# Selective scan: decays in PSUM scanned in two halves, all C products on VectorE, a new order of B spreads and front steps

## The chip, the cores and the metric

The kernel runs on one core of a Trainium2 chip. The core has five engines with a queue each: TensorE (PE, matmuls), VectorE (DVE), ScalarE (ACT), GpSimd (POOL) and SyncE (SP, which only issues transfers here). Each takes its instructions in program order; semaphores order work between them. SBUF is the working memory; PSUM has eight banks of 512 float32 words for each of the 128 partitions. The metric is device time in microseconds of one execution of the whole program, as the median of several runs.

## The reference

The program is a stack of eight residual blocks on a [4, 512, 256] input: a gated delta rule, a mixture of experts, a selective scan, the experts again, a window attention, a second mixture, a causal attention and that mixture again. The change lies in the third block. Cut to what matters:

```python
A = -jnp.exp(A_log)                                  # [256, 16]
xp = jnp.einsum('bld,pd->blp', x, W_x)               # x is layer-normed, b=4, l=512, d=256
delta_p, B_proj, C_proj = xp[..., :64], xp[..., 64:80], xp[..., 80:]
delta = jax.nn.softplus(jnp.einsum('blr,dr->bld', delta_p, W_dt) + b_dt)
A_bar = jnp.exp(jnp.einsum('bld,dn->bldn', delta, A))
Bx = jnp.einsum('bld,bln->bldn', delta, B_proj) * x[..., None]
h = A_bar[:, t] * h + Bx[:, t]                       # for each step t, h is [b, d, n]
y[:, t] = jnp.einsum('bdn,bn->bd', h, C_proj[:, t])
out = y + x * D
```

## The kernel before

The block is `selective_scan`. Tokens lie along the free dimension, channels on the partitions; the 256 channels are two halves of 128 (`KD` = 2, each half `BANK` = 512 tokens long). Work is cut into 64 units `g`: four batches `b` of 512 tokens times 16 state indices `n`, with `b, n = divmod(g, 16)`. For each unit,

- TensorE spreads row n of B over all partitions by a matmul with a 0/1 matrix (`spread_b`, L1174, bank 0), and row n of C (`spread_c`, L1180, banks 1 and 2 in turn);
- ScalarE copies the B row to SBUF (`b_out`, L1257, four buffers) and makes the decays exp(a_n * delta), one instruction for each half (`decay_out`, L1271 and L1273), into a tile `decay` in SBUF with three buffers of 1024 words. The first word of the second half is a zero, written once, so that one scan over 1024 words starts anew there;
- GpSimd makes the drive, delta * x * B (`drive_out`, L1316, three buffers);
- VectorE scans: state = decay * state + drive over 1024 words (`scan`, L1353);
- the C product, state * C, into `read` (three buffers): on VectorE for three of four units (`read_out`, L1361, with C read from PSUM); for every fourth (`BY_POOL` = 4) on GpSimd (L1325), for which ScalarE copies the C row to SBUF (`c_out`, L1263);
- TensorE sums over n by two matmuls with the identity, which accumulate in two y banks (L1208). There are two pairs of y banks, banks 3 to 6, used by alternate batches (`y_bank`).

Each batch also has front steps, made during the batch ahead: `project` (L1155), `split` on ScalarE (L1231, L1235) and `rest` on VectorE (L1345), which split the projection into a high and a low part, `steps` (L1165), `sides` on ScalarE (L1244 to L1251: softplus from absolute value, relu, exponential and logarithm, with a table load for the logarithm and another for the exponentials after it), and `steps_out` on GpSimd (L1302, L1306: delta, and delta * x). At its end a batch has `y_out` on VectorE (L1370, adds D * x), `turn` on TensorE (L1190, transposes back) and `add` on VectorE (L1378, into the residual).

What sets the order is the order of the code in each engine's block, written out by hand: no scheduler moves anything. An engine stands at the first instruction whose semaphore wait isn't met, and all behind it stand too. In each unit TensorE waits for the C product, sums, spreads C two units ahead, then spreads B four units ahead. ScalarE copies B three units ahead, then makes the decay two units ahead. VectorE scans unit g, then makes the C product of unit g - 1.

Of the kernel before, what the change touches and what calls it, by code (L numbers as in the profile page):

```python
# [33 lines left out]
P = 128  # L34
# [1024 lines left out]
def selective_scan(nc, c, psum, x, normed, w):  # L1059
# [5 lines left out]
    BY_POOL = 4  # L1065
    with ExitStack() as st:
# [17 lines left out]
        c_row = sb("c_row", [P, BANK])  # L1084
        decay = sb("decay", [P, 3, WIDE])
# [5 lines left out]
        def weights(s, block):  # L1091
# [13 lines left out]
            def _(pool):  # L1105
# [3 lines left out]
                step(nc.gpsimd.memset(decay[:, :, BANK:BANK + 1], 0.0))  # L1109
# [13 lines left out]
        def y_bank(b, k):  # L1123
            return 3 + 2 * (b % 2) + k

        def dve_reads(g):
            return g // BY_POOL * (BY_POOL - 1) + min(g % BY_POOL + 1, BY_POOL - 1)

        def by_pool(g):
            return g % BY_POOL == BY_POOL - 1  # L1130

        def pool_reads(g):
            return (g + 1) // BY_POOL

# [3 lines left out]
        with signals(nc, "neg_ready xp_psum dt_ready high_ready both_ready pre_psum sides_ready exp_done log_done sum_ready "  # L1138
                         "delta_ready spread_b spread_c b_out c_out decay_ready drive_ready state_ready dve_read pool_read "
                         "summed y_ready turned added") as s, nc.Block() as block:  # L1140

            def wait_read(eng, g):
                if by_pool(g):
                    eng.wait_ge(s.pool_read, pool_reads(g))
                else:
                    eng.wait_ge(s.dve_read, dve_reads(g))

            @block.tensor
            def _(pe):
                def project(b):  # L1150

                    if b > 1:
                        pe.wait_ge(s.added, 2 * (b - 1))
                    for q in range(KD):
                        mm = nc.tensor.matmul(psum[:, y_bank(b, 0), :], wx[:, q, :],  # L1155
                                              normed_t[:, q, b * BANK:(b + 1) * BANK],
                                              start=(q == 0), stop=(q == KD - 1))
                    mm.then_inc(s.xp_psum, 1)

                def steps(b):  # L1160

                    pe.wait_ge(s.dt_ready, b + 1)
                    pe.wait_ge(s.both_ready, b + 1)
                    for k in range(KD):
                        mm = nc.tensor.matmul(psum[:, y_bank(b, k), :], wdt[:, k * P:(k + 1) * P], dt_in[:, :],  # L1165
                                              start=True, stop=True)
                    mm.then_inc(s.pre_psum, 1)

                def spread_b(g):
# [4 lines left out]
                    nc.tensor.matmul(psum[:, 0, :], pick[:, g % N, :], both[:, g // N % 2, :], start=True,  # L1174
# [2575 lines left out]
```

## Time and profile before

| | us |
|---|---|
| median of 3 runs | 4551.7 |
| lowest and highest | 4542.19, 4553.47 |
| the profiled execution, its own time | 4549.45 |
| its span | 4547.6 |
| busy over the whole span: TensorE, VectorE, ScalarE, GpSimd | 3674.5, 2612.6, 1542.7, 1006.0 |

Most of the program is other blocks, which the change leaves as they are. The page's 40 slices are 113.7 us each; the selective scan covers slices 20 to 23, in which GpSimd is at 5 to 7 tenths, where it has 1 in the first block, and the granted TensorE clock is at 7 and 8 tenths.

How to read the rows below: times are us from the span's start unless marked ns. In the timeline a row is start, duration, engine, line, operation, output and inputs, a count of merged instructions, and in brackets how long the engine stood idle ahead of it and who released it. A duration begins when the instruction is handed to its engine, so what it then stands still for is part of it.

### The profile page before, as it was taken

The page shows a single profiled execution, that of the slowest core. Times are in us where ns is not written, and L with a number is a line of the kernel's source. Part 1 is how long each engine was busy: PE and PEld are TensorE (multiplying, and loading weights), DVE is VectorE, ACT ScalarE, POOL GpSimd, SP SyncE. Part 2 cuts the span into 40 slices and gives each one's busy share as a digit, 9 for nine tenths or more (in the row PEclk, how much of TensorE's full clock was granted, in tenths as well). Part 3 has the DMA queues.
Part 4 walks back from the last instruction along what each step waited for, and adds up shares of the span by engine and source line. Part 5 has one row for each costly group of instructions (what it writes and reads, how often), then busy time and mean ns, then how long its engine had stood idle before and what let it go on. Part 6 is the DMA issues. An engine that isn't in the chain of part 4 may idle for free. (4 is left out here: it accounts for less than half of the span.)

```text
span 4547.6 us, 60155 instructions
## 1 busy us (share of the span) xinstructions
PE 3674.5 (81%) x23213; PEld 3124.0 (69%) x23246; DVE 2612.6 (57%) x4877; ACT 1542.7 (34%) x2830; POOL 1006.0 (22%) x714
## 2 busy tenths in 40 slices
PE   4888888888888888867456574786899969959998
PEld 3888888888888888855222264675788856648887
DVE  3666666666666666653666744343566655536665
ACT  2444444444444444432433332122111114421111
POOL 2111111111111111122676524002211020040110
PEclk7999999999999999988777787796899979969999
DMA  2000000000000000022000033751100033310000
GB/s 75 25 22 25 25 25 25 25 25 25 25 25 25 25 25 25 2 73 81 2 0 0 14 99 85 182 134 40 42 22 8 1 99 99 85 60 1 22 8 19
DMA packets 125466, 185.04 MB, mean 41 GB/s; under 512 B 47456, under 2 KB 93952, under 8 KB 121024
## 3 DMA queue, kind: packets, MB, share of 16 engines
q1 hardware_dynamic: 122112, 172.81, 12.9%
q0 software_dynamic: 3072, 8.39, 0.6%
q8 instruction: 187, 3.06, 0.3%
q14 instruction: 95, 0.78, 0.1%
HBM read 132.72 MB, written 47.14 MB: 40 GB/s over the span
## 5 line engine op out<-in xcount | busy, mean ns | idle before, releaser
L3469 DVE SCALAR_TENSOR_TENSOR conv<-psum,w_conv,conv 128x511 f32<-128x511 f32 (+2 forms) x576 | 424.8, 747 | 170.9 <-ACT conv L3370 157.3
L974 ACT ACTIVATE silu<-psum 128x512 f32<-128x512 f32 x192 | 114.8, 598 | 764.1 <-PE psum L911 764.1
L3610 DVE COPY_PREDICATED inv_t<-below_t,psum 128x512 f32<-128x512 int8 x192 | 140.3, 731 | 306.2 <-PE psum L3313 305.2
L1208 PE MATMUL psum<-read,ident 128*128 128x512 f32 x256 | 179.3, 839 | 162.8 <-DVE read L1361 103.6
L1044 DVE TENSOR_TENSOR product<-silu,psum 128x512 f32<-128x512 f32 x192 | 131.8, 687 | 310.6 <-ACT silu L974 309.2
L1353 DVE TENSOR_TENSOR_SCAN state<-decay,drive 128x1024 f32<-128x1024 f32 x64 | 213.7, 3344 | 94.4 <-ACT decay L1273 87.6
L933 PE MATMUL psum<-downh,hiddenl 128*128 128x256 f32 x768 | 221.7, 289 | 25.0 <-DVE x L1034 16.4
L3370 ACT ACTIVATE conv<-psum,w_conv 128x512 f32<-128x512 f32 x192 | 130.9, 683 | 323.2 <-PE psum L3193 323.1
L1208 PEld LDWEIGHTS psum<-read,ident 128*128 128x128 f32 x256 | 60.2, 255 | 238.4 <-DVE read L1361 119.8
L1316 POOL TENSOR_TENSOR drive<-delta_x,b_row 128x1024 f32<-128x1024 f32 x64 | 199.6, 3125 | 91.9 <-ACT b_row L1257 91.6
L933 PE MATMUL psum<-downh,hiddenh 128*128 128x256 f32 x768 | 219.9, 286 | 0.0
L3306 PE MATMUL psum<-inv_t,lower 128*128 128x128 f32 x1536 | 219.8, 290 | 0.0
L933 PE MATMUL psum<-downl,hiddenh 128*128 128x256 f32 x768 | 219.7, 286 | 0.0
L3306 PEld LDWEIGHTS psum<-inv_t,lower 128*128 128x128 f32 x1536 | 205.1, 208 | 0.0
L3193 PE MATMUL psum<-tokensh,w_qkvl 128*128 128x512 f32 x384 | 171.4, 446 | 28.7 <-DVE conv L3469 16.5
L3300 PE MATMUL psum<-ident,inv_t 128*128 128x128 f32 x768 | 129.2, 296 | 80.0 <-POOL inv_t L3165 80.0
L3216 PEld LDWEIGHTS psum<-ones,square 128*128 128x128 f32 x1024 | 151.0, 229 | 60.9 <-ACT square L3380 56.6
L3216 PE MATMUL psum<-ones,square 128*128 128x1 f32 x1024 | 147.3, 274 | 55.2 <-ACT square L3380 55.2
L3180 POOL TENSOR_TENSOR state<-state,gates 128x512 f32<-128x512 f32 x48 | 50.4, 1051 | 634.3 <-PE psum L3330 634.3
L3436 ACT ACTIVATE inv_m<-psum 128x512 f32<-128x512 f32 x192 | 114.0, 594 | 199.9 <-PE psum L3300 199.9
L3313 PE MATMUL psum<-half,inv_m 128*128 128x128 f32 x1536 | 179.4, 275 | 0.0
L3165 POOL COPY inv_t<-square 32x512 f32<-32x512 f32 x32 | 43.0, 1344 | 614.8 <-DVE square L3594 613.9
(570 smaller groups left out, 10201.5 us busy)
## 6 DMA issues: line engine op xcount, KB each, us to landing
log_rows<-L_attn_a_rows SPq DMA_DIRECT2D x16, 1024.0 KB, 4.9
normed<-L_attn_a_rows SPq DMA_DIRECT2D x16, 1024.0 KB, 4.7
ks<-L_attn_a_stack_k SPq DMA_DIRECT2D x32, 448.0 KB, 7.2
raw<-L_ffn_experts SPq DMA_DIRECT2D x16, 768.0 KB, 4.4
L_attn_a_stack_k<-flat_k SPq DMA_DIRECT2D x24, 392.0 KB, 5.3
qs<-L_attn_a_stack_q SPq DMA_DIRECT2D x32, 280.0 KB, 5.8
qs<-L_attn_b_stack_q SPq DMA_DIRECT2D x32, 256.0 KB, 4.5
ks<-L_attn_b_stack_k SPq DMA_DIRECT2D x32, 256.0 KB, 4.8
```

Source lines behind the costliest of these rows:

```text
L933: mm = nc.tensor.matmul(psum[:, 6 + k // 2, (k % 2) * D:(k % 2 + 1) * D], hidden[a][:, u % 2, k * P:(k + 1) * P], down_p[r][:, g % 2, t * ...
L1044: step(nc.vector.tensor_tensor(now, silu[:, u % 2, :], psum[:, 2 + u % 2, :], ALU.mult))
L1208: mm = nc.tensor.matmul(psum[:, y_bank(b, k), :], c.ident[:, :], read[:, g % 3, k * BANK:(k + 1) * BANK], start=(n == 0), stop=(n == N - 1))
L1316: nc.gpsimd.tensor_tensor(pair(drive[:, g % 3, :]), pair(delta_x[:, b % 2, :]), b_row[:, g % 4:g % 4 + 1, :].to_broadcast([P, KD, BANK]), ...
L1353: nc.vector.tensor_tensor_scan(state[:, g % 3, :], decay[:, g % 3, :], drive[:, g % 3, :], 0.0, ALU.mult, ALU.add).then_inc(s.state_ready, 1)
L3193: mm = nc.tensor.matmul(out, parts[a][:, q, :], tokens[e][:, q, moving], start=(q == 0 and n == 0), stop=(q == KD - 1 and n == 2))
L3216: mm = nc.tensor.matmul(sums(a * TILES + b * BT + t, 1), square[:, a, t * P:(t + 1) * P], c.ones[:, 0:1], start=True, stop=True)
L3306: mm = nc.tensor.matmul(psum[:, 2 * g, b * P:(b + 1) * P], lower[:, g, b, :], inv_t[:, g, b, :], start=True, stop=True)
L3313: mm = nc.tensor.matmul(psum[:, 2 * g + 1, b * P:(b + 1) * P], inv[:, g, b, :], half[:, g, b, :], start=True, stop=True)
L3370: nc.scalar.activation(conv[:, h % 2, u, :], psum[:, 4 + u % 2, :], ACT.Copy, scale=w_conv[:, u % 3, TAPS - 1:TAPS]).then_inc(s.tap_done, 1)
L3469: ins = nc.vector.scalar_tensor_tensor(out=conv[:, h % 2, u, back:SEQ], in0=psum[:, 4 + u % 2, 0:SEQ - back], scalar=w_conv[:, u % 3, TAPS ...
L3610: nc.vector.copy_predicated(inv_t[:, g, :, :], below_t[:, n:n + 1, :].to_broadcast([P, BATCH, P]), psum[:, 2 * g + 1, :].rearrange(bank4, ...
```

## The change

- The tile `decay` goes. `decay_out(g, k)` writes each half of the decays to a PSUM bank of its own (banks 5 and 6), and `scan` becomes two scans of 512 words, each with its decay from PSUM and its drive from SBUF. Each bank holds one decay: decay (g + 1, k) waits until scan (g, k) has read its bank.
- All C products run on VectorE; the copies of C on ScalarE (`c_out`) and the products on GpSimd go.
- In TensorE's loop `spread_b(g + 4)` stands ahead of the wait for the C product of unit g. In ScalarE's loop the two decays of the next unit stand ahead of the B copy.
- One pair of y banks (3 and 4) instead of two; so the first sums of a batch wait for the y products of the batch ahead, which move one place earlier on VectorE (ahead of a C product, in unit 1).
- All front steps, and the transposes at the end, use one bank (7, `FRONT`) in turn. `steps` becomes `step_sizes(b, 0)` and `(b, 1)`, `sides` is cut in four, `turn` and `add` in two, `steps_out` in two, and they are placed at other units n.

On TensorE, in the loop, at units 0 to 2 of the first batch (`read,ident` are the sums, L1208 before and L1193 now; `both,pick` are the spreads, of C at L1180 and L1161, of B at L1174 and L1155; L1136 is the projection). Before:

```order
L1208 MATMUL psum<-read,ident 128x512 x2
L1180 MATMUL psum<-both,pick 128x512
L1174 MATMUL psum<-both,pick 128x512
L1208 MATMUL psum<-read,ident 128x512 x2
L1180 MATMUL psum<-both,pick 128x512
L1174 MATMUL psum<-both,pick 128x512
```

Now:

```order
L1155 MATMUL psum<-both,pick 128x512 x3
L1193 MATMUL psum<-read,ident 128x512 x2
L1161 MATMUL psum<-both,pick 128x512
L1136 MATMUL psum<-normed_t,wx 128x512 x2
L1155 MATMUL psum<-both,pick 128x512
L1193 MATMUL psum<-read,ident 128x512 x2
L1161 MATMUL psum<-both,pick 128x512
```

The B spread has moved from behind the sums of its turn to ahead of them, and the projection of the next batch from unit 6 to unit 0.

On ScalarE, where the logarithm for the next batch stands (L1241, at unit 9 now; `psum<-delta,a_neg` are the decays; the two rows of `mag<-mag` are exponential and logarithm). Now:

```order
L1255 ACTIVATE psum<-delta,a_neg 128x512 x2
L1247 ACTIVATE b_row<-psum 128x512
L1237 ACTIVATE mag<-mag 128x1024
L1255 ACTIVATE psum<-delta,a_neg 128x512 x2
L1247 ACTIVATE b_row<-psum 128x512
L1241 ACT_TABLE_LOAD
L1241 ACTIVATE mag<-mag 128x1024
L1255 ACT_TABLE_LOAD
L1255 ACTIVATE psum<-delta,a_neg 128x512 x2
```

Before, the B copy stood ahead of the decays, and there were two pairs of decays ahead of the loop:

```order
L1257 ACTIVATE b_row<-psum 128x512
L1271 ACTIVATE decay<-delta,a_neg 128x512
L1273 ACTIVATE decay<-delta,a_neg 128x511
L1263 ACTIVATE c_row<-psum 128x512
L1257 ACTIVATE b_row<-psum 128x512
L1271 ACTIVATE decay<-delta,a_neg 128x512
```

The decays have moved ahead of the B copy, the copy of C is gone, and a unit with the logarithm has both table loads between its decays and those of the next.

The diff, cut to its core:

```diff
...
     UNITS = BATCH * N
-    BY_POOL = 4
+    B_BANK, C_BANK, Y_BANK, DECAY_BANK, FRONT = 0, 1, 3, 5, 7
...
-        c_row = sb("c_row", [P, BANK])
-        decay = sb("decay", [P, 3, WIDE])
...
                 def project(b):
...
-                    if b > 1:
-                        pe.wait_ge(s.added, 2 * (b - 1))
+                    if b > 2:
+                        pe.wait_ge(s.added, 2 * (b - 2))
+                    if b > 0:
+                        pe.wait_ge(s.sides_ready, KD * b)
...
+                def step_sizes(b, k):
+
+                    if k == 0:
+                        pe.wait_ge(s.dt_ready, b + 1)
+                        pe.wait_ge(s.both_ready, b + 1)
+                    else:
+                        pe.wait_ge(s.sides_ready, KD * b + 1)
+                    nc.tensor.matmul(psum[:, FRONT, :], wdt[:, k * P:(k + 1) * P], dt_in[:, :], start=True, stop=True)\
+                        .then_inc(s.pre_psum, 1)
...
+                def turn(b, j):
+                    if j == 0:
+                        pe.wait_ge(s.y_ready, KD * (b + 1))
+                        if b + 1 < BATCH:
+                            pe.wait_ge(s.sides_ready, KD * (b + 2))
+                    else:
+                        pe.wait_ge(s.added, 2 * b + 1)
+                    for i in (2 * j, 2 * j + 1):
                         for k in range(KD):
...
+                    mm.then_inc(s.turned, 1)
...
                 for g in range(UNITS):
                     b, n = divmod(g, N)
-                    wait_read(pe, g)
-                    if n == 0:
-                        pe.wait_ge(s.sides_ready, b + 1)
+                    if g + 4 < UNITS:
+                        spread_b(g + 4)
+                    if n == 0 and b > 0:
+                        pe.wait_ge(s.y_ready, KD * b)
+                    pe.wait_ge(s.read_ready, g + 1)
                     for k in range(KD):
-                        mm = nc.tensor.matmul(psum[:, y_bank(b, k), :], c.ident[:, :],
+                        mm = nc.tensor.matmul(psum[:, Y_BANK + k, :], c.ident[:, :],
                                               read[:, g % 3, k * BANK:(k + 1) * BANK], start=(n == 0), stop=(n == N - 1))
                     mm.then_inc(s.summed, 1)
                     if g + 2 < UNITS:
                         spread_c(g + 2)
-                    if g + 4 < UNITS:
-                        spread_b(g + 4)
-                    if n == 3 and b > 0:
-                        turn(b - 1)
-                    if n == 6 and b + 1 < BATCH:
-                        project(b + 1)
-                    if n == 8 and b + 1 < BATCH:
-                        steps(b + 1)
-                turn(BATCH - 1)
+                    if b + 1 < BATCH:
+                        if n == 0:
+                            project(b + 1)
+                        if n == 2:
+                            step_sizes(b + 1, 0)
+                        if n == 4:
+                            step_sizes(b + 1, 1)
+                    if b > 0 and n == 8:
+                        turn(b - 1, 0)
+                    if b > 0 and n == 10:
+                        turn(b - 1, 1)
+                turn(BATCH - 1, 0)
+                turn(BATCH - 1, 1)
...
+                def sides(b, k):
+
+                    act.wait_ge(s.pre_psum, KD * b + k + 1)
+                    if b > 0 and k == 0:
...
+                    now = slice(k * BANK, (k + 1) * BANK)
+                    nc.scalar.activation(mag[:, now], psum[:, FRONT, :], ACT.Abs, bias=b_dt[:, k:k + 1])
+                    nc.scalar.activation(above[:, now], psum[:, FRONT, :], ACT.Relu, bias=b_dt[:, k:k + 1])\
+                        .then_inc(s.sides_ready, 1)
...
+                def mag_exp(b):
+                    act.wait_ge(s.sides_ready, KD * (b + 1))
                     nc.scalar.activation(mag[:, :], mag[:, :], ACT.Exp, scale=-1.0).then_inc(s.exp_done, 1)
+
+                def mag_log(b):
                     act.wait_ge(s.exp_done, b + 1)
                     nc.scalar.activation(mag[:, :], mag[:, :], ACT.Ln, bias=1.0).then_inc(s.log_done, 1)
...
+                def decay_out(g, k):
                     b, n = divmod(g, N)
-                    if n == 0:
+                    if n == 0 and k == 0:
                         act.wait_ge(s.sum_ready, b + 1)
-                    if g >= 3:
-                        act.wait_ge(s.state_ready, g - 2)
-                    nc.scalar.activation(decay[:, g % 3, 0:BANK], delta[:, b % 2, 0:BANK], ACT.Exp,
-                                         scale=a_neg[:, 0, n:n + 1])
-                    nc.scalar.activation(decay[:, g % 3, BANK + 1:WIDE], delta[:, b % 2, BANK + 1:WIDE], ACT.Exp,
-                                         scale=a_neg[:, 1, n:n + 1]).then_inc(s.decay_ready, 1)
+                    if g >= 1:
+                        act.wait_ge(s.scanned, KD * (g - 1) + k + 1)
+                    nc.scalar.activation(psum[:, DECAY_BANK + k, :], delta[:, b % 2, k * BANK:(k + 1) * BANK], ACT.Exp,
+                                         scale=a_neg[:, k, n:n + 1]).then_inc(s.decay_ready, 1)
...
                 for g in range(UNITS):
                     b, n = divmod(g, N)
-                    if by_pool(g):
-                        c_out(g)
+                    if g + 1 < UNITS:
+                        decay_out(g + 1, 0)
+                        decay_out(g + 1, 1)
                     if g + 3 < UNITS:
                         b_out(g + 3)
-                    if g + 2 < UNITS:
-                        decay_out(g + 2)
-                    if n == 7 and b + 1 < BATCH:
-                        split(b + 1)
-                    if n == 9 and b + 1 < BATCH:
-                        sides(b + 1)
+                    if b + 1 < BATCH:
+                        if n == 3:
+                            split(b + 1)
+                        if n == 5:
+                            sides(b + 1, 0)
+                        if n == 7:
+                            sides(b + 1, 1)
+                        if n == 8:
+                            mag_exp(b + 1)
+                        if n == 9:
+                            mag_log(b + 1)
...
-                def read_out(g):
-                    pool.wait_ge(s.c_out, pool_reads(g))
-                    pool.wait_ge(s.state_ready, g + 1)
-                    if g >= 3:
-                        pool.wait_ge(s.summed, g - 2)
-                    nc.gpsimd.tensor_tensor(pair(read[:, g % 3, :]), pair(state[:, g % 3, :]),
-                                            c_row[:, None, :].to_broadcast([P, KD, BANK]), ALU.mult)\
-                        .then_inc(s.pool_read, 1)
-
...
                     if n == 10 and b + 1 < BATCH:
-                        steps_out(b + 1)
+                        sum_out(b + 1)
+                    if n == 12 and b + 1 < BATCH:
+                        delta_out(b + 1)
...
                 def scan(g):
-                    dve.wait_ge(s.decay_ready, g + 1)
                     dve.wait_ge(s.drive_ready, g + 1)
                     if g >= 3:
-                        wait_read(dve, g - 3)
-                    nc.vector.tensor_tensor_scan(state[:, g % 3, :], decay[:, g % 3, :], drive[:, g % 3, :],
-                                                 0.0, ALU.mult, ALU.add).then_inc(s.state_ready, 1)
+                        dve.wait_ge(s.read_ready, g - 2)
+                    for k in range(KD):
+                        dve.wait_ge(s.decay_ready, KD * g + k + 1)
+                        now = slice(k * BANK, (k + 1) * BANK)
+                        ins = nc.vector.tensor_tensor_scan(state[:, g % 3, now], psum[:, DECAY_BANK + k, :],
+                                                           drive[:, g % 3, now], 0.0, ALU.mult, ALU.add)
+                        ins.then_inc(s.scanned, 1)
...
                 rest(0)
                 for g in range(UNITS):
                     b, n = divmod(g, N)
                     scan(g)
-                    if g > 0 and not by_pool(g - 1):
+                    if n == 1 and b > 0:
+                        y_out(b - 1)
+                    if g > 0:
                         read_out(g - 1)
-                    if n == 2 and b > 0:
-                        y_out(b - 1)
-                    if n == 4 and b > 0:
-                        add(b - 1)
-                    if n == 8 and b + 1 < BATCH:
+                    if n == 3 and b + 1 < BATCH:
                         rest(b + 1)
+                    if b > 0 and n == 10:
+                        add(b - 1, 0)
+                    if b > 0 and n == 12:
+                        add(b - 1, 1)
+                read_out(UNITS - 1)
                 y_out(BATCH - 1)
-                add(BATCH - 1)
+                for j in range(2):
+                    add(BATCH - 1, j)
...
```

## Rows read from the trace of the kernel before

**Rows 1.** Windows, the stage: length, busy us (count) by engine, granted clock, DMA.

```profile
2180.00:2594.00 414.00, 238.62 (x447) 103.93 (x446) 278.82 (x133) 157.47 (x252) 278.48 (x88) 0.76 0.00 0
```

**Rows 2.** Groups by line, 2160 to 2600: busy us, mean ns, idle before, releasers.

```profile
L1353 DVE TENSOR_TENSOR_SCAN state<-decay,drive 128x1024 f32<-128x1024 f32 x64 | 213.7, 3344 | 94.4 <-ACT decay L1273 87.6 <-POOL drive L1316 6.7
L1316 POOL TENSOR_TENSOR drive<-delta_x,b_row 128x1024 f32<-128x1024 f32 x64 | 199.6, 3125 | 91.9 <-ACT b_row L1257 91.6 <-issue 0.2
...
L1271 ACT ACTIVATE decay<-delta,a_neg 128x512 f32<-128x512 f32 x64 | 45.6, 713 | 0.0
...
L1257 ACT ACTIVATE b_row<-psum 128x512 f32<-128x512 f32 x64 | 38.1, 595 | 232.1 <-PE psum L1174 232.1
...
L1251 ACT ACT_TABLE_LOAD x4 | 5.1, 1283 | 0.1
...
L1251 ACT ACTIVATE mag<-mag 128x1024 f32<-128x1024 f32 x4 | 4.2, 1057 | 0.0
```

**Rows 3.** Waits, 2160 to 2600, by engine: us in total, times, longest.

```profile
DVE state L1353 <- ACT decay L1273: 87.6, 28, 15.4
DVE x L1378 <- PE psum L1190: 22.0, 4, 7.7
...
ACT b_row L1257 <- PE psum L1174: 232.1, 56, 12.8
...
PE psum L1208 <- DVE read L1361: 103.6, 32, 13.0
PE psum L1208 <- POOL read L1325: 59.2, 14, 10.5
```

**Rows 4.** Timeline of VectorE and GpSimd, 2247 to 2256.

```profile
2247.25 2.34 POOL L1316 TENSOR_TENSOR drive<-delta_x,b_row 128x1024 f32<-128x1024 f32 x1
...
2247.69 4.06 DVE L1353 TENSOR_TENSOR_SCAN state<-decay,drive 128x1024 f32<-128x1024 f32 x1
...
2250.50 3.39 POOL L1316 TENSOR_TENSOR drive<-delta_x,b_row 128x1024 f32<-128x1024 f32 x1 [0.91 <-ACT b_row L1257]
...
2251.78 1.22 DVE L1361 TENSOR_TENSOR read<-state,psum 128x1024 f32<-128x1024 f32 x1
2252.91 3.12 DVE L1353 TENSOR_TENSOR_SCAN state<-decay,drive 128x1024 f32<-128x1024 f32 x1
```

**Rows 5.** Timeline of VectorE, a scan with nothing beside it.

```profile
2331.42 2.28 DVE L1353 TENSOR_TENSOR_SCAN state<-decay,drive 128x1024 f32<-128x1024 f32 x1
2333.62 1.19 DVE L1361 TENSOR_TENSOR read<-state,psum 128x1024 f32<-128x1024 f32 x1
```

**Rows 6.** Timeline of VectorE and GpSimd, two residual adds beside a drive.

```profile
2425.47 1.29 DVE L1378 TENSOR_TENSOR x<-psum,x 128x512 f32<-128x512 f32 x2 [6.79 <-PE psum L1190]
2425.64 2.35 POOL L1316 TENSOR_TENSOR drive<-delta_x,b_row 128x1024 f32<-128x1024 f32 x1 [2.50 <-ACT b_row L1257]
```

**Rows 7.** Single lines on VectorE: ns least/median/most, first and last start.

```profile
L1361 DVE TENSOR_TENSOR read<-state,psum x48: 1186/1189/1222, 2208.0 to 2582.6; 128x1024 f32<-128x1024 f32 x48
...
L1378 DVE TENSOR_TENSOR x<-psum,x x8: 680/686/693, 2326.1 to 2591.3; 128x512 f32<-128x512 f32 x8
...
L707 DVE TENSOR_TENSOR workl<-product,workh x16: 691/692/3784, 2016.9 to 2763.9; 128x512 fp32r<-128x512 f32 x16
```

**Rows 8.** Timeline of TensorE: sums (four records to a unit) at both clocks.

```profile
2363.95 1.98 PE L1208 MATMUL psum<-read,ident 128*128 128x512 f32 x4 [2.09 <-DVE read L1361]
...
2461.40 3.78 PE L1208 MATMUL psum<-read,ident 128*128 128x512 f32 x4
...
2465.83 1.92 PE L1208 MATMUL psum<-read,ident 128*128 128x512 f32 x4
```

**Rows 9.** Timeline of VectorE: the first scan, and the end of the stage.

```profile
2199.30 8.62 DVE L1353 TENSOR_TENSOR_SCAN state<-decay,drive 128x1024 f32<-128x1024 f32 x2 [15.41 <-ACT decay L1273]
...
2588.59 1.41 DVE L1370 SCALAR_TENSOR_TENSOR y_t<-normed_t,d_col,psum 128x512 f32<-128x512 f32 x2 [4.76 <-PE psum L1208]
2590.74 1.29 DVE L1378 TENSOR_TENSOR x<-psum,x 128x512 f32<-128x512 f32 x2 [0.75 <-PE psum L1190]
```

More of the change, by code:

```diff
@@ L1108, in _ @@
                 step(nc.gpsimd.memset(both[0:R, :, :].bitcast(F32), 0.0))
-                step(nc.gpsimd.memset(decay[:, :, BANK:BANK + 1], 0.0))
                 for part in range(2):
@@ L1173, in spread_b @@
                         pe.wait_ge(s.both_ready, g // N + 1)
-                    nc.tensor.matmul(psum[:, 0, :], pick[:, g % N, :], both[:, g // N % 2, :], start=True,
+                    nc.tensor.matmul(psum[:, B_BANK, :], pick[:, g % N, :], both[:, g // N % 2, :], start=True,
                                      stop=True).then_inc(s.spread_b, 1)
@@ L1178, in spread_c @@
                     if g >= 2:
-                        wait_read(pe, g - 2)
-                    nc.tensor.matmul(psum[:, 1 + g % 2, :], pick[:, N + g % N, :], both[:, g // N % 2, :],
+                        pe.wait_ge(s.read_ready, g - 1)
+                    nc.tensor.matmul(psum[:, C_BANK + g % 2, :], pick[:, N + g % N, :], both[:, g // N % 2, :],
                                      start=True, stop=True).then_inc(s.spread_c, 1)
-                def turn(b):
-                    pe.wait_ge(s.y_ready, KD * (b + 1))
-                    if b > 0:
-                        pe.wait_ge(s.added, 2 * b)
-                    for i in range(BT):
-                        bank = 7 if i < 2 else y_bank(b, 0)
+                def turn(b, j):
[6 more added lines that the diff above has]
+                    for i in (2 * j, 2 * j + 1):
                         for k in range(KD):
-                            mm = nc.tensor.transpose(psum[:, bank, (i % 2) * D + k * P:(i % 2) * D + (k + 1) * P],
+                            mm = nc.tensor.transpose(psum[:, FRONT, (i % 2) * D + k * P:(i % 2) * D + (k + 1) * P],
                                                      y_t[:, k, i * P:(i + 1) * P], c.ident[:, :])
-                        if i % 2 == 1:
-                            mm.then_inc(s.turned, 1)
+                    mm.then_inc(s.turned, 1)
                 project(0)
-                steps(0)
+                step_sizes(0, 0)
+                step_sizes(0, 1)
                 for g in range(3):
@@ L1361, in read_out @@
                     nc.vector.tensor_tensor(pair(read[:, g % 3, :]), pair(state[:, g % 3, :]),
[L1362 to L1363 removed]
+                                            psum[:, C_BANK + g % 2:C_BANK + g % 2 + 1, :].to_broadcast([P, KD, BANK]),
+                                            ALU.mult).then_inc(s.read_ready, 1)
                 def y_out(b):
```

89 lines of the change are left out of this document (25 added, 64 removed).

## The prediction

> **What bounds the kernel now.** I read the windows first, to find the stage: the change touches only the selective scan, which runs from 2180 to 2594 us of the span. There VectorE is busy for 279 of 414 us, GpSimd for as many, TensorE for 239 at a mean granted clock of 0.76 [rows 1]. No engine is full, so the groups by line come next. The reader is to see that one scan of 1024 steps takes 3344 ns in the mean [rows 2], while one that nothing disturbs takes 2.28, and 2.20 from its start to the next instruction's [rows 5]. The timeline shows where the rest goes [rows 4]: the drive product on GpSimd runs from 2247.25 to 2249.59; the scan that begins at 2247.69 ends 2.16 us after that product's end; the next product, begun at 2250.50, ends 2.14 us after that scan's end; the next scan ends 2.14 after that. The two take turns: when they meet, each stands still until the other is done. Over 64 scans this is 64 x (3.34 - 2.28) = 68 us. The C product in between (2251.78, one SBUF and one PSUM input) takes its usual 1.22 beside the same GpSimd product.
>
> The waits come last. VectorE waits 87.6 us for decays, 15.4 of it ahead of the first scan [rows 3, 9]. ScalarE is not slow: it waits 232 us for the B row, and the next decay stands behind that copy in its queue. The B row is late because its spread stands behind the sums in TensorE's queue, and these wait 103.6 us for VectorE's C products and 59.2 for GpSimd's [rows 3]. So the loop of waits runs through all four engines, and GpSimd's C product, every fourth, is its slowest link. The residual adds wait another 22.0 us for the transposes.
>
> From the first scan (2199.30) to the end of the last add (2592.03) the stage takes 392.7 us [rows 9]. That is what the change can move.
>
> **The change part by part.** I build VectorE's time anew, since I find it to be what ends last, and then check each other engine against it.
>
> *Scan.* A unit has two scans of 512 steps, each with its decay in PSUM and its drive in SBUF. No row shows a scan with an input in PSUM, nor one of 512. The whole one costs 2.20 [rows 5]; if none of this is fixed, half is 1.10. Products of VectorE give the other end: one of 512 takes 686 ns, one of 1024 takes 1189 [rows 7], so 2 x 0.686 - 1.189 = 0.18 us is fixed, and half a scan is (2.20 - 0.18) / 2 + 0.18 = 1.19. I take 1.15, the middle. That PSUM costs nothing more I take from products of 512: 686 ns with an input in PSUM, 692 with both in SBUF [rows 7].
>
> The Trainium skill speaks against this: "VectorE: DVE Perf Modes", section "The TRN2 errata", lists 120 fixed cycles for an input from PSUM against 58 from SBUF. By it each half would cost an estimated 62 / 0.96 = 65 ns more, all 128 of them 8 us. The sum would give 4412 for 4404. The rows of products do not show that difference.
>
> *The turns.* With one input in PSUM a scan reads SBUF once. The nearest operation is the residual add, with the same inputs: two of them took 1.29 us, 0.65 each, beside a drive product of 2.35, and neither was longer than alone [rows 6, 7]. All 48 C products, also with one input in SBUF, lie between 1186 and 1222 ns although GpSimd was busy two thirds of the time [rows 1, 7]. So I let the 68 us go. What would come instead is a rival.
>
> *C products.* The 16 on GpSimd move to VectorE, which then does 64 at 1.11 (2252.91 - 2251.78 = 1.13 at most [rows 4]; 1189 ns recorded less the 0.08 by which a scan's record exceeds its start-to-start [rows 5]). GpSimd is left with 64 drives of 2.35 and eight sums; the copies of C on ScalarE go.
>
> A unit is then 2 x 1.15 + 1.11 = 3.41 us on VectorE; 64 make 218.2.
>
> *Does anything else need more than 3.41?* GpSimd: 2.35 [rows 6]. ScalarE: two decays at 0.71 and a B row at 0.6, 2.0 [rows 2]. TensorE: at the lower clock a unit took 2465.83 - 2461.40 = 4.43 us, at the full clock half of that, 2.2 [rows 8]. [...] At the lower clock it would be busy without a break, which is what it did before each rise. So I take the full clock.
>
> *The new waits.* Each decay bank holds one decay, so a decay waits for the scan that read it. Queued behind it on ScalarE are the second decay and the B row. After the end of scan half k VectorE has 1.15 + 1.11 us of other work before it needs that half again; the decay takes 0.71. Covered by 1.5 us. If that cover is gone, the difference is paid in each unit. The B spread on TensorE now waits for ScalarE's copy two units ahead of the sum behind it; that copy comes a whole unit earlier than the C product which the sum waits for, so it costs nothing.
>
> *Three batch changes.* The two y products now run before the sums of the next batch may begin, because there is one pair of y banks: 1.4 us of VectorE [rows 9], and about 1.0 when TensorE, late by this and by the projection, holds up a B row. Adds: 1.3, with no wait, since the transposes are issued two units ahead. The low-part subtraction: 0.7, and 0.8 of wait, because ScalarE does a decay, a B row and the high-part copy (0.7 + 0.6 + 0.6) while VectorE has a C product of 1.11. Logarithm: ScalarE does a decay, a B row, a table load of 1.28, the logarithm of 1.06, a load again and a decay [rows 2], 5.6 in all, where VectorE has 1.11 + 2.30 + 1.11 = 4.5 of cover; 1.1 of wait. Sum 6.3, three times 18.9. Most of it was there before in other form.
>
> *Front and end.* The step sizes of the first batch go through one bank, so the second matmul waits for ScalarE's two reads of the first: 0.9 (half a us to 1.5). After the last C product: the rest of one sum and another, 2.7; y 1.4; two transposes and adds in turn, 2.6; hand-overs 0.3: 7.0.
>
> New stage: 0.9 + 218.2 + 18.9 + 7.0 = 245.0 us, against 392.7. Gain 147.7. The profiled execution took 4549.45, which would become 4401.8; it lies 2.3 below the median of the runs, so the forecast for the median is 4551.7 - 147.7 = **4404**.
>
> **The rivals.**
>
> *A, a wait in each unit.* Something in the ring of semaphores costs VectorE half a microsecond per unit: 32 us, 4436. For it: the ring is tight for a B row, which is ready only about half a us before ScalarE reaches it. Against: two further us of cover behind that.
>
> *B, the turns remain.* If a scan with one input in SBUF still excludes GpSimd, a unit is 2.30 + 2.35 = 4.65, with the C product beside the drive: 64 x 1.24 = 79 more, 4483. Against: the adds beside a drive.
>
> *C, TensorE stays at the lower clock.* 4.43 per unit, 64 x 1.02 = 65 more, 4469. For it: the clock fell often in this stage. Against: after 2.09 idle it was still full.
>
> *D, slower than before.* A scan that reads PSUM may need more cycles per step, since its result feeds the next step. The stage is longer than before when 64 x (2s + 1.11) + 26.8 exceeds 392.7, that is when a half takes s above 2.30 us, twice my 1.15. At 2.6 the time would be 64 x 6.31 + 26.8 = 430.6, 38 over before: 4590. Against: products of 512 with PSUM are no slower. For it: nothing but that no row shows such a scan.
>
> **How the numbers follow.** The forecast (4389 to 4424, by a half scan of 1.10 to 1.19, and 18 to 42 us in place of the 26.8 of front, batch changes and end) gets 0.76, A 0.11, B 0.05, C 0.04, D 0.04. The range 4389 to 4442 holds the forecast and some 0.06 of A; just under 2 in 10 stay out, nearly all above. A measurement of this kernel can tell about 0.3%, 14 us, from no change. All but D are faster: 0.96. Of D a quarter, a half near 2.3 us, would be no change: 0.01; slower 0.03.
>
> **What would show it.** Scans at about 1.2 us recorded, with little spread, and drives at 2.35: if either is stretched, B. VectorE above 90% busy over a stage of some 245 us: if it waits for decays in every unit, A; if its waits end with TensorE and the granted clock stays below 0.8, C. A median scan above 2.3: D. Three short waits for decays of about 1 us, one to a batch, behind the logarithm's table loads. The forecast is wrong by its largest term if a half scan is not 1.10 to 1.19: each 0.1 us is 12.8 us.

## The result, and the profile after

| | before, us | after, us |
|---|---|---|
| median of the runs (four each) | 4547.3 | 4405.7 |
| lowest and highest | 4542.19, 4553.47 | 4403.45, 4419.95 |
| the profiled execution | 4549.45 | 4419.95 |
| its span | 4547.6 | 4418.4 |
| the stage, first scan to end of last add | 392.7 | 243.1 |
| first scan at | 2199.30 | 2203.61 |
| end of the last add to end of span | 1955.6 | 1971.7 |

The ratio of after to before is 0.969 (95% interval 0.967 to 0.971): 142 us less, 4405.7 against the 4404 predicted. The stage gave up 149.6 us. In the profiled pair the span fell by only 129.2, since the first scan came 4.3 us later and the work behind the stage took 16.1 more. That work is the same code in both. The window attention, the second block behind the scan, accounts for that: from its first normalization to the next block's it took 389.9 us at a granted clock of 0.74, against 372.5 at 0.78 in before. In a second execution of after (x0 below) that stretch took 364.3 at 0.81. So below I compare stages, and totals only over several runs.

The window of the stage in after (length, busy us and count of TensorE, its weight loads, VectorE, ScalarE, GpSimd, then granted clock and DMA), to be laid beside [rows 1]:

```profile
2200.00:2448.00 248.00, 182.36 (x435) 79.94 (x435) 228.30 (x211) 144.76 (x220) 165.82 (x71) 0.93 0.00 0
```

VectorE is busy 92% of the time, where it had 67, and the granted clock is 0.93, where it was 0.76. The groups by line, 2150 to 2470 (busy us, mean ns of one | idle ahead, and what ended it), beside [rows 2]:

```profile
L1309 POOL TENSOR_TENSOR drive<-delta_x,b_row 128x1024 f32<-128x1024 f32 x64 | 150.7, 2364 | 64.8 <-ACT b_row L1247 64.7
L1340 DVE TENSOR_TENSOR_SCAN state<-psum,drive 128x512 f32<-128x512 f32 x128 | 149.0, 1204 | 20.4 <-POOL drive L1309 17.7 <-ACT psum L1255 2.6
...
L1255 ACT ACTIVATE psum<-delta,a_neg 128x512 f32<-128x512 f32 x128 | 87.8, 691 | 72.5 <-DVE state L1340 71.8
L1349 DVE TENSOR_TENSOR read<-state,psum 128x1024 f32<-128x1024 f32 x64 | 76.3, 1193 | 0.0
L1247 ACT ACTIVATE b_row<-psum 128x512 f32<-128x512 f32 x64 | 37.4, 584 | 19.1 <-PE psum L1155 18.8
```

A drive takes 2364 ns in the mean, where it took 3125, and a half scan 1204; all 128 half scans lie between 1193 and 1225, all 64 drives between 2343 and 2385. ScalarE's wait for the B row fell from 232 us to 19; it now waits for VectorE's scans, as an engine does that is ahead of the one that sets the pace. All but 2.6 us of the scans' idle time is the wait ahead of the first one. VectorE's waits, 2150 to 2470 (us in total, times, longest), beside [rows 3]; `both` waiting for `both` is the low-part subtraction, which needs ScalarE's copy of the high part:

```profile
DVE state L1340 <- POOL drive L1309: 17.7, 1, 17.7
DVE both L1330 <- ACT both L1220: 11.3, 4, 4.5
...
DVE y_t L1358 <- PE psum L1193: 2.7, 1, 2.7
DVE state L1340 <- ACT psum L1255: 2.6, 3, 1.3
DVE x L1365 <- PE psum L1173: 2.6, 3, 1.1
```

The 72 us of waits for decays inside the stage are three, 2.6 in sum. The timeline of VectorE shows a unit, the two kinds of wait at a batch change, and the end, beside [rows 4, 9]:

```profile
2203.61 4.64 DVE L1340 TENSOR_TENSOR_SCAN state<-psum,drive 128x512 f32<-128x512 f32 x4 [17.69 <-POOL drive L1309]
...
2209.28 2.33 DVE L1340 TENSOR_TENSOR_SCAN state<-psum,drive 128x512 f32<-128x512 f32 x2
2211.53 1.19 DVE L1349 TENSOR_TENSOR read<-state,psum 128x1024 f32<-128x1024 f32 x1
2212.64 2.33 DVE L1340 TENSOR_TENSOR_SCAN state<-psum,drive 128x512 f32<-128x512 f32 x2
...
2219.18 0.70 DVE L1330 TENSOR_TENSOR both<-psum,both 32x512 fp32r<-32x512 f32 x1 [3.10 <-ACT both L1220]
...
2244.79 2.34 DVE L1340 TENSOR_TENSOR_SCAN state<-psum,drive 128x512 f32<-128x512 f32 x2 [1.27 <-ACT psum L1255]
...
2442.44 1.40 DVE L1358 SCALAR_TENSOR_TENSOR y_t<-normed_t,d_col,psum 128x512 f32<-128x512 f32 x2 [2.66 <-PE psum L1193]
...
2446.03 0.69 DVE L1365 TENSOR_TENSOR x<-psum,x 128x512 f32<-128x512 f32 x1 [0.75 <-PE psum L1173]
```

From start to start, two half scans take 2211.53 - 2209.28 = 2.25 us and the C product 1.11: a unit is 3.36.

### The profile page after: what moved, and what is told of

It reads as the page before. It is cut to its first block and busy times, and to the rows that moved or that the text cites. A ratio compares the mean times of both kernels' runs of the same rounds, so it can differ in the third digit from the quotient of the medians.

```text
span 4418.4 us, 60218 instructions
## 1 busy us (share of the span) xinstructions
PE 3647.0 (83%) x23246; PEld 3114.4 (70%) x23246; DVE 2561.1 (58%) x4957; ACT 1540.3 (35%) x2814; POOL 897.4 (20%) x697
## 3 DMA queue, kind: packets, MB, share of 16 engines
q1 hardware_dynamic: 122112, 172.81, 13.4%
## 5 line engine op out<-in xcount | busy, mean ns | idle before, releaser
L1193 PE MATMUL psum<-read,ident 128*128 128x512 f32 x256 | 135.0, 653 | 54.2 <-DVE read L1349 54.2
L933 PEld LDWEIGHTS psum<-downh,hiddenl 128*128 128x128 f32 x768 | 148.5, 193 | 43.7 <-issue 33.7
L3303 PEld LDWEIGHTS psum<-half,inv_m 128*128 128x128 f32 x1536 | 175.4, 192 | 0.0
L1309 POOL TENSOR_TENSOR drive<-delta_x,b_row 128x1024 f32<-128x1024 f32 x64 | 150.7, 2364 | 64.8 <-ACT b_row L1247 64.7
```

Of the source, the lines that this page charges most:

```text
L933: mm = nc.tensor.matmul(psum[:, 6 + k // 2, (k % 2) * D:(k % 2 + 1) * D], hidden[a][:, u % 2, k * P:(k + 1) * P], down_p[r][:, g % 2, t * ...
L1193: mm = nc.tensor.matmul(psum[:, Y_BANK + k, :], c.ident[:, :], read[:, g % 3, k * BANK:(k + 1) * BANK], start=(n == 0), stop=(n == N - 1))
L1309: nc.gpsimd.tensor_tensor(pair(drive[:, g % 3, :]), pair(delta_x[:, b % 2, :]), b_row[:, g % 4:g % 4 + 1, :].to_broadcast([P, KD, BANK]), ...
L3303: mm = nc.tensor.matmul(psum[:, 2 * g + 1, b * P:(b + 1) * P], inv[:, g, b, :], half[:, g, b, :], start=True, stop=True)
```

## The experiments

Two theories could explain the gain. The *turns* theory: the scans no longer exclude GpSimd, because their decays come from PSUM. The *order* theory: the waits for decays go, because B is spread ahead of the wait for the C product and GpSimd's C product leaves the ring. The prediction had priced the turns at 68 us and given the rest mostly to the order. Four kernels separate them: two undo one part in after, two do one part alone in before. Each of these four was one execution (before took 4557.89 beside them), so its stage is what counts. After's own stage lies between 242.8 and 245.4 us in three executions; before's was taken from one.

**The changed kernel again (x0_after),** as the measure for the others:

> The kernel after once more, on the chip and in the rounds of the next three, so that they can be set against it. Total 4403 to 4420 as before, stage 243.

Stage 242.8 us, as expected; total 4402.46, half a microsecond under the range; ratio 0.969 (0.966 to 0.973). Its waits for the high part (one of the four lies ahead of the first scan) and for decays:

```profile
DVE both L1330 <- ACT both L1220: 10.2, 4, 3.8
...
DVE state L1340 <- ACT psum L1255: 2.6, 3, 1.3
```

**Decays back in SBUF (x1_decay_sbuf).** All of the change but the place of the decays; still halves, still the new order.

```diff
+decay = sb("decay", [P, KD, BANK])
-nc.scalar.activation(psum[:, DECAY_BANK + k, :], delta[...], ACT.Exp, ...
+nc.scalar.activation(decay[:, k, :], delta[...], ACT.Exp, ...
-nc.vector.tensor_tensor_scan(state[...], psum[:, DECAY_BANK + k, :], ...
+nc.vector.tensor_tensor_scan(state[...], decay[:, k, :], ...
```

> The kernel after, with the two decay halves written to SBUF in place of PSUM; the order, the waits and the halves stay. The stage (first scan to the end of the last residual add) took 243 us with PSUM. Theory of the turns: scans have two SBUF inputs again and exclude GpSimd, so 128 half scans of 1.12, 64 drives of 2.33 and 6 sums of 2.35 lie one after the other, 306 us at the least; stage 313 to 335, drives and scans recorded well above 2.35 and 1.2. Rival, the order: with decays in time the turns are hidden by VectorE's C products; stage 250 to 270.

Stage 360.0 us, total 4526.51. That is above what either theory said: with the rest of the change in place, PSUM is worth 360.0 - 243.1 = 117 us, not 68. The groups by line:

```profile
L1341 DVE TENSOR_TENSOR_SCAN state<-decay,drive 128x512 f32<-128x512 f32 x128 | 272.4, 2167 | 16.8 <-POOL drive L1310 16.7
...
L1310 POOL TENSOR_TENSOR drive<-delta_x,b_row 128x1024 f32<-128x1024 f32 x64 | 187.9, 2941 | 137.2 <-ACT b_row L1248 137.1
```

And the timeline of VectorE, GpSimd and ScalarE in a usual unit, then of VectorE and GpSimd at a batch change:

```profile
2238.40 1.19 DVE L1350 TENSOR_TENSOR read<-state,psum 128x1024 f32<-128x1024 f32 x1
2238.51 0.72 ACT L1256 ACTIVATE decay<-delta,a_neg 128x512 f32<-128x512 f32 x1 [2.52 <-DVE state L1341]
2239.14 0.58 ACT L1248 ACTIVATE b_row<-psum 128x512 f32<-128x512 f32 x1
2239.51 4.45 DVE L1341 TENSOR_TENSOR_SCAN state<-decay,drive 128x512 f32<-128x512 f32 x2
2239.79 3.09 POOL L1310 TENSOR_TENSOR drive<-delta_x,b_row 128x1024 f32<-128x1024 f32 x1 [2.40 <-ACT b_row L1248]
...
2243.89 1.19 DVE L1350 TENSOR_TENSOR read<-state,psum 128x1024 f32<-128x1024 f32 x1
...
2301.92 1.21 DVE L1350 TENSOR_TENSOR read<-state,psum 128x1024 f32<-128x1024 f32 x1
2302.01 2.35 POOL L1310 TENSOR_TENSOR drive<-delta_x,b_row 128x1024 f32<-128x1024 f32 x1 [2.40 <-ACT b_row L1248]
2303.05 3.51 DVE L1341 TENSOR_TENSOR_SCAN state<-decay,drive 128x512 f32<-128x512 f32 x2
...
2307.60 2.33 DVE L1341 TENSOR_TENSOR_SCAN state<-decay,drive 128x512 f32<-128x512 f32 x2
...
2309.85 1.19 DVE L1350 TENSOR_TENSOR read<-state,psum 128x1024 f32<-128x1024 f32 x1
```

VectorE's scans wait for nothing after the first (16.7 us ahead of it), and yet a half scan takes 2167 ns: (2167 - 1204) x 128 = 123 us of standing still, recorded as work. The pair at 2303.05 shows it: it lasts 3.51 us instead of 2.33, and the drive beside it, begun before, runs until 2304.36. The C product at 2301.92, with C from PSUM, takes its usual 1.21 beside the same drive. An undisturbed pair, in the last two rows, takes 2309.85 - 2307.60 = 2.25 us: exactly as with the decays in PSUM. So PSUM makes no scan faster; it takes away the exclusion.

The usual unit shows why the exclusion costs so much here. The second decay of a unit waits for the scan half that reads its buffer, the B copy stands behind that decay, and the drive waits for the B copy. So the drive starts 1.39 us after the C product (2238.40 to 2239.79), when the C product, 1.11, is over and the next scan has begun: it stretches to 3.09 us, the pair of scans to 4.45, and the unit lasts 2243.89 - 2238.40 = 5.49 us, against 3.36. Of the 64 drives 41 start 1.28 to 1.45 us after a C product. x1 keeps one buffer for each half, as the PSUM banks do; before had three for the whole decay. What more buffers in SBUF would do under the new order was not tried, so the 117 us are the price of SBUF in this order and with one buffer.

The Trainium skill, "SBUF — State Buffer", section "SBUF: two separate sides", states such a lock, held for a whole instruction, between a VectorE operation with two SBUF inputs and a GpSimd operation that reads SBUF. After (1204 ns) and x1 (2167) agree with it.

**B spread back behind the sums (x2_spread_late).** All of the change but that order.

```diff
 for g in range(UNITS):
-    if g + 4 < UNITS:
-        spread_b(g + 4)
 ...
     if g + 2 < UNITS:
         spread_c(g + 2)
+    if g + 4 < UNITS:
+        spread_b(g + 4)
```

> The kernel after, with the B spread moved back behind the sums of its turn on TensorE; ScalarE's order stays (decays ahead of the B copy). Theory of the turns: the order is the smaller part; the B copy blocks ScalarE until about 4.1 us after a scan, the next decay is ready at 4.8 where VectorE wants it at 4.5: 0.3 per unit, stage 245 to 265. Rival, the order: the B spread behind the sums was what made decays late, so they are late again in every unit; stage 290 or more.

Stage 292.3 us, total 4435.87. That is in the rival's range, though decays come late 30 times in 64 units and not in every one: the order of the B spread is worth 292.3 - 243.1 = 49 us. The group of the scans:

```profile
L1340 DVE TENSOR_TENSOR_SCAN state<-psum,drive 128x512 f32<-128x512 f32 x128 | 149.4, 1209 | 58.0 <-ACT psum L1255 41.2 <-POOL drive L1309 16.7
```

Two waits of the loop, 2199 to 2493:

```profile
ACT b_row L1247 <- PE psum L1155: 131.5, 57, 5.2
...
DVE state L1340 <- ACT psum L1255: 41.2, 30, 4.0
```

And a window inside the stage, its columns those of the window of after:

```profile
2205.00:2435.00 230.00, 154.56 (x335) 68.29 (x336) 176.79 (x161) 111.64 (x175) 128.66 (x55) 0.86 0.00 0
```

The scans are not stretched (1209 ns). The waits for decays are back, 41.2 us for 2.6, behind a B row that waits 131.5 us for its spread; they are 39 of the 49 us. The granted clock also fell, from 0.93 to 0.86, and what part of the 49 goes through slower sums was not separated. Nor was ScalarE's new order (decays ahead of the B copy) tried alone.

**One part alone in before.** First all C products on VectorE (x5_before_dve_c):

```diff
 def dve_reads(g):
-    return g // BY_POOL * (BY_POOL - 1) + min(g % BY_POOL + 1, BY_POOL - 1)
+    return g + 1
 def by_pool(g):
-    return g % BY_POOL == BY_POOL - 1
+    return False
 ...
+read_out(UNITS - 1)
```

> The kernel before, with all 64 C products on VectorE and none on GpSimd; decays stay in SBUF and the order stays. Stage before 392.7. Theory of the turns: 16 GpSimd products of 2.33 leave the sequence of scans and GpSimd's work, which falls from 341 to 304 us, and VectorE gains 18 of products: stage 340 to 365. Rival, the ring: GpSimd's product is its slowest link, so without it 59 us of TensorE's wait and as much of the decays' go: stage 320 to 335.

Then only the spread moved ahead of the wait (x6_before_spread):

```diff
 for g in range(UNITS):
+    if g + 4 < UNITS:
+        spread_b(g + 4)
     wait_read(pe, g)
 ...
-    if g + 4 < UNITS:
-        spread_b(g + 4)
```

> The kernel before, with the B spread moved ahead of the wait for the C product on TensorE and nothing else. Theory of the turns: scans (64 x 2.20), drives (64 x 2.33), GpSimd products (16 x 2.33) and sums exclude each other, 341 us that no order shortens: stage 350 to 385. Rival, the ring: the 72 us for which VectorE waits for decays go: stage 310 to 325.

x5: 366.9 us (total 4530.99). x6: 356.5 (4520.72). The order theory had 320 to 335 and 310 to 325. Neither kernel comes near that; the turns theory's 340 to 365 is missed by 2 for x5, and its 350 to 385 holds for x6. The groups by line, of x5:

```profile
L1353 DVE TENSOR_TENSOR_SCAN state<-decay,drive 128x1024 f32<-128x1024 f32 x64 | 209.6, 3276 | 70.4 <-ACT decay L1273 66.9 <-issue 3.4
```

and of x6:

```profile
L1353 DVE TENSOR_TENSOR_SCAN state<-decay,drive 128x1024 f32<-128x1024 f32 x64 | 233.3, 3653 | 53.8 <-ACT decay L1273 40.3 <-issue 6.8 <-POOL drive L1316 6.7
L1316 POOL TENSOR_TENSOR drive<-delta_x,b_row 128x1024 f32<-128x1024 f32 x64 | 229.2, 3603 | 20.4 <-ACT b_row L1257 11.2 <-DVE state L1353 9.1
```

In x5 the waits for decays fall by 20.7 us, to 66.9 from the 87.6 of [rows 3]. That is most of what x5 gained, but far from the 59 expected of the ring's slowest link: GpSimd's C product held up a part of the ring only. In x6 they are halved, to 40.3, but the scans grow from 3344 to 3653 ns and the drives from 3125 to 3603. GpSimd waits for its B row 11.2 us in place of the 91.6 of [rows 2], so it meets the scans more often, and part of what the waits gave up comes back as stretched instructions. Put together:

| kernel | decays in | B spread | C products | stage, us |
|---|---|---|---|---|
| before | SBUF | behind | 3 of 4 on VectorE | 392.7 |
| x5 | SBUF | behind | VectorE | 366.9 |
| x6 | SBUF | ahead | 3 of 4 on VectorE | 356.5 |
| x1 | SBUF | ahead | VectorE | 360.0 |
| x2 | PSUM | behind | VectorE | 292.3 |
| x3 (below) | PSUM | ahead | 3 of 4 on VectorE | 238.6 |
| after | PSUM | ahead | VectorE | 243.1 |

(x1, x2 and x3 have after's front steps, batch changes and order on ScalarE, and one buffer for a decay; x5 and x6 have those of before, and three.) The parts don't add. With the decays in SBUF everything else that the change does takes 33 us off; with it done, PSUM takes off another 117. The order of the B spread is worth 36 with the decays in SBUF and 49 with them in PSUM.

**Is the C products' move needed? (x3_pool_c)** After with the C products of n = 1, 5, 9 and 13 on GpSimd, and the copies of C on ScalarE for these.

```diff
+def by_pool(g):
+    return g % 4 == 1
 ...
+def c_out(g):            # ScalarE, behind b_out(g + 3)
+    act.wait_ge(s.spread_c, g + 1)
+    nc.scalar.activation(c_row[:, :], psum[:, C_BANK + g % 2, :], ACT.Copy)...
 ...
+def pool_out(g):         # GpSimd, behind drive_out(g + 2)
+    nc.gpsimd.tensor_tensor(pair(read[:, g % 3, :]), pair(state[:, g % 3, :]),
+                            c_row[:, None, :].to_broadcast([P, KD, BANK]), ALU.mult)...
```

> The kernel after, with every fourth C product (n = 1, 5, 9, 13) back on GpSimd and its C row copied by ScalarE. Theory of the turns: a scan with one input in SBUF leaves GpSimd alone, so GpSimd's products cost VectorE nothing and VectorE is rid of 16 x 1.11 = 18 us: stage 226 to 232, GpSimd at 2.35 an operation. Rival, the ring: a product on GpSimd is the slowest link whatever the scan reads, TensorE's sums wait for it again and the decays and spreads behind them: stage 243 to 260.

Stage 238.6 us, total 4406.3 (ratio 0.969, 0.965 to 0.973), so no different from x0's 4402.5. Groups by line:

```profile
L1372 DVE TENSOR_TENSOR_SCAN state<-psum,drive 128x512 f32<-128x512 f32 x128 | 148.4, 1207 | 28.4 <-POOL drive L1330 17.6 <-ACT psum L1274 10.7
...
L1339 POOL TENSOR_TENSOR read<-state,c_row 128x1024 f32<-128x1024 f32 x16 | 37.8, 2363 | 16.6 <-ACT c_row L1266 16.6
```

VectorE's waits:

```profile
DVE both L1362 <- ACT both L1233: 13.4, 4, 3.8
...
DVE state L1372 <- ACT psum L1274: 10.7, 6, 2.9
```

Neither expectation holds. No turns came back (scans 1207, GpSimd's product 2363), and VectorE was spared 16 x 1.11 = 17.8 us. But the waits for decays grew from 2.6 to 10.7 and those for the high part from 10.2 to 13.4; with these 11.3 us the gain should be 6.5, and it is 4.2. So the move to VectorE is not needed for the gain.

**The batch change one unit later (x4_rest_later).** The first step-size matmul at n = 3 instead of 2, `rest` at n = 4 instead of 3.

```diff
-if n == 2:
+if n == 3:
     step_sizes(b + 1, 0)
 ...
-if n == 3 and b + 1 < BATCH:
+if n == 4 and b + 1 < BATCH:
     rest(b + 1)
```

> The kernel after, with the low-part subtraction on VectorE one unit later (n = 4) and the first step-size matmul one unit later (n = 3). The three waits for the high part (3.10, 1.04 and 2.71 us in the profile of after) should go: stage 236 to 238. Rival: what is behind is late anyway, ScalarE's step sizes then hold up the decays: stage 242 to 245.

Stage 238.4 us, just above the 236 to 238 expected, total 4401.14 (0.969, 0.965 to 0.972). The waits for the high part inside the loop are gone (only the one ahead of the first scan is left); those for decays rise by 2.3 us:

```profile
DVE both L1330 <- ACT both L1220: 4.3, 1, 4.3
...
DVE state L1340 <- ACT psum L1255: 4.9, 6, 1.3
```

**Both (x7_both),** and once more in five executions beside after itself (x9_both_again, x8_after_again); no other edits than the two above.

> Both of the last two edits. If both hold and are independent: stage 219 to 226, total some 20 us under the kernel after, 4380 to 4390. If GpSimd, which then has 64 x 2.36 + 16 x 2.35 + 6 x 2.35 = 203 us of work in the loop, gets in the way at the batch changes: 228 to 234.

> The changed kernel as it is, in five rounds, as the measure for the kernel that runs beside it: stage 242 to 244 us, total 4400 to 4407.

> The changed kernel with every fourth C product of the pairs back on GpSimd and the step sizes and the rest of the next batch one state later, in five rounds. If the 13 us by which its stage was shorter reach the total, it ends 9 to 15 us ahead of the changed kernel on this chip (ratio to the kernel before about 0.966 against 0.969); if what follows the scan gives them back, the two end within 3 us of each other.

| | stage, us | median, us | lowest, highest | ratio to before |
|---|---|---|---|---|
| x0, after | 242.8 | 4402.5 | 4392.6, 4413.1 | 0.969 (0.966 to 0.973) |
| x7, both edits | 229.9 | 4393.3 | 4377.9, 4398.0 | 0.965 (0.962 to 0.969) |
| x8, after | 245.4 | 4396.1 | 4391.8, 4403.7 | 0.967 (0.965 to 0.968) |
| x9, both edits | 232.4 | 4387.6 | 4378.3, 4396.6 | 0.964 (0.962 to 0.967) |

x7 ends in the range of its second case, but not for the reason given there: once the scans have begun, VectorE waits 0.9 us for drives in x7, and 10.7 for decays. x8 missed both of its ranges, the stage by 1.4 us above and the total by 3.9 below. The stage is 13 us shorter in both pairs, more than the 4.2 + 4.4 that the edits gave singly, and the medians are 9.2 and 8.6 lower. That is just below the 9 to 15 expected, and the intervals overlap. So this version is probably ahead of after by some 9 us, 0.2%; the runs don't prove it, nor why the two edits together give more than their sum. VectorE's waits in the last one, x9:

```profile
DVE state L1372 <- POOL drive L1330: 18.6, 3, 17.7
DVE state L1372 <- ACT psum L1274: 12.4, 9, 2.9
...
DVE both L1362 <- ACT both L1233: 4.7, 1, 4.7
```

## Why the prediction was right, step by step

**The sum.** Predicted stage 245.0, measured 243.1, and 242.8 and 245.4 in the other two executions.

| term | predicted, us | measured, us |
|---|---|---|
| front | 0.9 | 2.3 |
| 64 units | 64 x 3.41 = 218.2 | 64 x 3.36 = 215.0 |
| three batch changes | 18.9 | 21.1 (what the other terms leave of 243.1) |
| end, after the last C product | 7.0 | 7.0 |

The front does not lie between the first scan and the last add, so it should not have been added to that stage; without it the sum is 244.1. It delays the first scan: from the first low-part subtraction to that scan 18.4 us, against 16.1 before. The rest is out by -3.2 and +2.2 us, which nearly cancel. That the median came within 2 us of 4404 is in part luck too: the forecast took its 147.7 from 4551.7, and before's median over four runs is 4547.3, from which it would be 4399.6; the totals fell by 6 us less than predicted, although the stage fell by 2 more.

**The scan.** Right: the middle of 1.10 and 1.19 was 1.15, measured 2.25 / 2 = 1.125. That PSUM costs nothing more, which was taken from products, holds for scans: 2.25 a pair with the decays in either memory. "VectorE: DVE Perf Modes", section "The TRN2 errata", in the Trainium skill, would make each half an estimated 65 ns longer from PSUM. Neither the products of [rows 7] nor x1 show that.

**The turns.** That they go was right: scans at 1204 ns and drives at 2364, against 3344 and 3125 in [rows 2]. What failed is the price as a statement of cause. The 68 us are the stretch in the trace of before, where both engines also stood waiting, and an engine that waits can't collide. Once the waits are gone, more of each drive meets a scan: x1 stretches its scans by 123 us, 123 / 64 = 1.9 of each drive of 2.35. Rival B had priced turns that stay at 79 us, 1.24 in a unit, with the C product beside the drive. That held only where the drive starts with the C product, as at 2301.92 in x1; in most units it starts after it, and a unit takes 5.49 us, not 4.65. The stage says that the turns cost 117. So B would have given 4404 + 117 = 4521 rather than 4483. The forecast itself did not depend on the 68: it was built up anew from the instructions that VectorE has left.

**The waits for decays.** That they go was right, and the reason half so. The order of the B spread is what ends them (x2: 41.2 us back without it). "GpSimd's C product, every fourth, is its slowest link" fell: x5 takes it away from before and 66.9 of the 87.6 us of waits are left; x3 puts it back into after, where it takes 2363 ns for the 3834 of before, and the stage is 4 us shorter, not longer. In before the move was worth 26 us; with the rest of the change in place it gives nothing more.

**Nothing else needs more than 3.41.** Right. Inside the loop VectorE waits for three decays, 2.6 us in all, so A's half microsecond in each unit isn't there. TensorE's granted clock is 0.93, and its longest wait for a C product in the loop 2.3 us; in x2, where it waits for them up to 8.8 us, the clock is 0.86. So C did not come. D needed a half scan of 2.30 us.

**The batch changes.** The sum was near, its parts less so. The waits at the logarithm were 1.27, 0.68 and 0.67 where 1.1 each stood; the residual adds cost the 1.3 predicted and one wait of 1.1. The waits for the high part were 3.10, 1.04 and 2.71, not 0.8 each. The timeline of TensorE and ScalarE ahead of the first of them shows why:

```profile
2209.42 3.78 PE L1193 MATMUL psum<-read,ident 128*128 128x512 f32 x4 [1.38 <-DVE read L1349]
...
2213.43 2.06 PE L1136 MATMUL psum<-normed_t,wx 128*128 128x512 f32 x4
...
2215.76 0.60 ACT L1247 ACTIVATE b_row<-psum 128x512 f32<-128x512 f32 x1 [3.42 <-PE psum L1155]
...
2216.25 1.29 ACT L1255 ACTIVATE psum<-delta,a_neg 128x512 f32<-128x512 f32 x2
...
2217.93 0.60 ACT L1247 ACTIVATE b_row<-psum 128x512 f32<-128x512 f32 x1 [0.39 <-PE psum L1155]
...
2218.55 0.59 ACT L1220 ACTIVATE both<-psum 64x512 fp32r<-64x512 f32 x1
```

The next batch's projection (L1136) stands ahead of a B spread on TensorE, ScalarE waits 3.42 us for that spread, and the high part stands behind two B rows and two decays on ScalarE. In this first batch the sums ahead of the projection also ran at the lower clock, 3.78 us where the next took 1.88. So the term "about 1.0 when TensorE, late by this and by the projection, holds up a B row" is real, but it is paid at the high part and not at a decay: 3 x (1.0 + 0.8) = 5.4 predicted in the two terms together, 6.85 measured. x4, which puts one more unit ahead of the subtraction, removes these waits.

**The front.** Too small: 0.9 against 2.3, outside its half to 1.5. ScalarE waits 2.16 us for the second step-size matmul, in after and in x0, where it didn't wait in before. In x0 the way to the first scan is 17.4 us and not 18.4, because there ScalarE waits 1.39 us for the first of the two matmuls, and 2.34 in after.

## What to carry to other kernels

Where VectorE and GpSimd alternate, look for stretched instructions before idle time: an engine without a wait may still stand still, and a wait that is taken away can come back as stretch (x6), so price the exclusion at what it will be when all waits are gone, not at what the trace of before shows. In this kernel one operand in PSUM lifted it at no cost to the instruction itself. When the engine that will set the end is known, build its time up from instruction prices and check the others against it: that sum held to 2 us, with errors of 3 in its terms, although the price put on the turns was wrong by 50.

## What the runs showed of the hardware

- A scan stands still beside a GpSimd product when both its inputs are in SBUF (half scan 2167 ns in the mean, x1) and does not when one is in PSUM (1204); undisturbed it takes the same time either way, 2.25 us for two halves. Splitting a scan of 1024 in two cost only 0.05 us, 2.25 against the 2.20 of [rows 5].
- GpSimd's own C product, with both inputs in SBUF, runs at 2363 ns beside such scans and C products (x3): one PSUM operand on VectorE is enough for both engines.
- ScalarE writes a half of the decays to PSUM in 691 ns in the mean, and to SBUF in 721 (x1) and 713 [rows 2].
